# One semaphore increment for a group of VectorE instructions instead of one for each, in a graph network's edge passes

**Profiler page.** The page is one execution under the profiler, slowest core; times in us unless marked ns, Lnnn a source line. Parts: engine busy times, 40 slices in busy tenths (PEclk is TensorE's granted clock), DMA queues, the critical chain, the costliest instruction groups (busy, mean ns, idle before and its releaser), DMA issues. The chain is left out here.

```text
span 24558.4 us, 113573 instructions
## 1 busy us (share of the span) xinstructions
PE 4229.0 (17%) x22758; PEld 3216.6 (13%) x22758; DVE 11648.2 (47%) x32045; ACT 3105.6 (13%) x3839; POOL 11691.2 (48%) x12292
## 2 busy tenths in 40 slices
PE   1222234444440111112222211111100000000000
PEld 1111123333330100001111111111100000000000
DVE  4544454444446333333333355555645444565656
ACT  0110111111110111112222111111100000111111
POOL 5444434444442666654444544444465554544444
PEclk6555556666665555555555555555555555555555
DMA  1111111111115111111111122222222221222222
GB/s 60 38 38 35 39 47 43 43 43 43 43 40 204 47 49 48 52 43 43 43 43 43 44 74 80 75 82 72 76 58 57 60 63 58 86 97 89 97 95 83
DMA packets 546330, 1518.63 MB, mean 62 GB/s; under 512 B 263864, under 2 KB 264397, under 8 KB 494082
## 3 DMA queue, kind: packets, MB, share of 16 engines
q1 hardware_dynamic: 151550, 1028.87, 10.9%
q0 software_dynamic: 392160, 467.91, 8.9%
q10 hardware_dynamic: 2068, 16.12, 0.2%
HBM read 714.46 MB, written 803.57 MB: 62 GB/s over the span
## 5 line engine op out<-in xcount | busy, mean ns | idle before, releaser
L923 POOL DMA_INDIRECT rows<-tab,idx x6656 | 6291.9, 945 | 5757.6 <-DVE logits L1593 2639.5
L571 POOL DMA_INDIRECT moved_rows<-recs,sidx x1664 | 1618.0, 972 | 2367.4 <-DVE sidx L685 1869.1
L1226 DVE TENSOR_TENSOR_SCAN rows<-held,last,rows 128x64 f32<-128x64 f32 (+1 forms) x4992 | 1422.2, 336 | 2053.5 <-issue 1900.5
L923 POOL DMA_INDIRECT rows<-in_x,idx x1664 | 1588.3, 955 | 1694.4 <-DMA idx<-src_d 1194.9
L923 POOL DMA_INDIRECT rows<-sums,idx x1664 | 1569.9, 943 | 1594.9 <-DMA idx<-sedge 1095.4
L1613 DVE TENSOR_TENSOR_SCAN DN<-XB,last,VB 128x52 f32<-128x52 f32 x4096 | 1065.4, 313 | 1303.5 <-issue 1303.3
L1613 DVE TENSOR_TENSOR_SCAN DN<-XB,last,PB 128x52 f32<-128x52 f32 x4096 | 1046.2, 312 | 1183.3 <-issue 1119.1
L2033 DVE TENSOR_TENSOR_SCAN own<-keep_p,lastu,own 128x64 f32<-128x64 f32 x1690 | 544.7, 345 | 1208.6 <-issue 1197.4
L654 DVE CUSTOM_DVE_ANT_0 junk<-pV,ohh 128x98 f32<-128x98 f32 x1664 | 425.3, 256 | 1378.2 <-remote 1111.5
L1580 DVE TENSOR_TENSOR_SCAN H<-logits,H,neg_d 128x52 f32<-128x52 f32 x4096 | 903.2, 303 | 197.0 <-DMA klast<-dst_d 119.8
L986 PE MATMUL dist_ps<-dist_w,a3T 65*128 65x512 f32 x416 | 392.7, 1099 | 3260.0 <-ACT a3T L1010 2528.6
(11 more groups left out here) (416 smaller groups left out, 16421.4 us busy)
## 6 DMA issues: line engine op xcount, KB each, us to landing
sums<-DN SPq DMA_DIRECT2D x64, 3328.0 KB
sums<-rows SPq DMA_DIRECT2D x52, 2048.0 KB
rows<-tab,idx POOLq DMA_INDIRECT x6656
maxes<-H SPq DMA_DIRECT2D x64, 1664.0 KB
spread<-zeros SPq DMA_DIRECT2D x52, 1040.0 KB
own<-spread SPq DMA_DIRECT2D x26, 2080.0 KB
dists<-Y SPq DMA_DIRECT2D x104, 512.0 KB
recs<-sums SPq DMA_DIRECT2D x26, 2048.0 KB, 16.2
```

What stands on the lines that cost most here:

```text
L571: pool.indirect_dma_start(moved_rows if fill else rec, bass.IndirectOffsetOnAxis(ap=idx[b][:, j:j + 1], axis=0), recs[b][:, j, :], None).t ...
L923: pool.indirect_dma_start(rows[b][:, j, :], None, table, bass.IndirectOffsetOnAxis(ap=idx[b][:, j:j + 1], axis=0)).then_inc(rows_in[b], 16)
L1226: dve.tensor_tensor_scan(rows[b][:, :, f], k, rows[b][:, :, f], last[:, f:f + 1], ALU.mult, ALU.add).then_inc(scanned, 1)
```

**Starting point.**

- time, median of three runs: 24,517.51 us
- the three runs: 24,562.23, 24,517.51, 24,517.41 us
- span of the profiled execution: 24,558.4 us (the page gives no other time of it)
- busy: PE, PEld, DVE, ACT, POOL: 4,229.0, 3,216.6, 11,648.2, 3,105.6, 11,691.2 us
- instructions: 113,573
- mean granted TensorE clock: 0.548

**Reference program.**

```
x = layernorm(x + hypergraph(x, (src, dst)))           # L0: two convolutions
x = layernorm(x + edge_softmax(x, edge_attr_64))       # L1
x = layernorm(x + cosine(x, edge_weight, ...))         # L2
x = layernorm(x + distance_softmax(x, edge_attr_3))    # L3
```

```
# L0, twice: nodes to hyperedges (mean by dst), back to nodes (mean by src)
e   = B_inv * segment_sum((x @ W)[src], dst);  out = D_inv * segment_sum(e[dst], src) + b
# L1: softmax over the edges of a node, for each feature
eh  = edge_attr_64 @ W_fcr.T;  a = segment_softmax(eh, dst)
out = relu(segment_sum(a * ((h)[src] + eh), dst) + h @ loop_W)
# L2: edges weighted by the cosine of their ends, summed by src
# L3: logits = w1[dst] - w2[src] + d;  out = segment_sum(softmax(logits) * (w3[src] + d), dst)
#     d is a learned embedding of edge_attr_3: two matmuls with layer norm and gelu
```

**Modification.** Groups of DVE instructions increment their semaphore once, with the last one. All waits on these semaphores already stood for whole groups; their numbers are divided by the size of the group. It touches the one-hot tiles of the degree count (`ready`, four to one), the sort's one-hot tiles (`ohr`, two to one) and reverse scans (`tail`, 65 to one), the scans of `sum_pass` and `moved_pass` (`scanned`, 64 to one), of the softmax passes (`hs`, 64 to one; `summed`, 128 to one) and of L2 (`filled`, 65 to one; `scanned`, 64 to one). Instructions, their order, DMAs and buffers stay.

```diff
@@ Counting.dve and .pe
-                    dve.tensor_tensor(oh[:, :, :], v, u, ALU.is_equal).then_inc(self.ready, 1)
+                    t = dve.tensor_tensor(oh[:, :, :], v, u, ALU.is_equal)
+                t.then_inc(self.ready, 1)
...
-                pe.wait_ge(self.ready, (n + 1) * 4)
+                pe.wait_ge(self.ready, n + 1)
@@ sort_edges
-                        dve.tensor_tensor(dst[b][:, 4 * g:4 * g + 4, :], v, u, ALU.is_equal).then_inc(ohr, 1)
+                        t = dve.tensor_tensor(dst[b][:, 4 * g:4 * g + 4, :], v, u, ALU.is_equal)
+                    t.then_inc(ohr, 1)
...
-                                                   ALU.mult, ALU.add).then_inc(tail, 1)
+                                                       ALU.mult, ALU.add)
                     if g == NGP - 1:
-                        dve.wait_ge(tail, (ch + 1) * (F + 1))
+                        t.then_inc(tail, 1)
+                        dve.wait_ge(tail, ch + 1)
@@ sum_pass (moved_pass, similarity_pass's filled and scanned, softmax_pass's hs in the same way)
-                        sp.wait_ge(scanned, (i * 2 + b + 1) * F)
+                        sp.wait_ge(scanned, i * 2 + b + 1)
...
                     for f in range(F):
-                        dve.tensor_tensor_scan(rows[b][:, :, f], k, rows[b][:, :, f], last[:, f:f + 1],
-                                               ALU.mult, ALU.add).then_inc(scanned, 1)
-                    dve.wait_ge(scanned, (ch + 1) * F)
+                        t = dve.tensor_tensor_scan(rows[b][:, :, f], k, rows[b][:, :, f], last[:, f:f + 1],
+                                                   ALU.mult, ALU.add)
+                    t.then_inc(scanned, 1)
+                    dve.wait_ge(scanned, ch + 1)
@@ softmax_pass
-                                                       last[:, s_ * F + f:s_ * F + f + 1], ALU.mult, ALU.add).then_inc(summed, 1)
-                    dve.wait_ge(summed, (ch + 1) * 2 * F)
+                                                           last[:, s_ * F + f:s_ * F + f + 1], ALU.mult, ALU.add)
+                    t.then_inc(summed, 1)
+                    dve.wait_ge(summed, ch + 1)
```

More of the change, by code:

```diff
@@ L626, in digits @@
                     if not zero(i):
-                        dve.wait_ge(ohr, ch * 2 * NGP - 2 * NGP)
+                        dve.wait_ge(ohr, ch * NGP - NGP)
                     dve.tensor_scalar(di[:, 0, :], raw[b][:, 0, :], P - 1, None, ALU.bitwise_and).then_inc(dg, 1)
@@ L699, in fill_part @@
                             v = ec[:, ::-1] if f == F else recs[b][:, ::-1, f]
-                            dve.tensor_tensor_scan(recs[b][:, ::-1, f], nxp[:, ::-1], v, after[:, f:f + 1],
-                                                   ALU.mult, ALU.add).then_inc(tail, 1)
+                            t = dve.tensor_tensor_scan(recs[b][:, ::-1, f], nxp[:, ::-1], v, after[:, f:f + 1],
+                                                       ALU.mult, ALU.add)
                     if g == NGP - 1:
-                        dve.wait_ge(tail, (ch + 1) * (F + 1))
+                        t.then_inc(tail, 1)
+                        dve.wait_ge(tail, ch + 1)
                         dve.tensor_copy(after[:, :], recs[b][:, 0, 0:F + 1]).then_inc(kept, 1)
@@ L731, in turn @@
                         pe.wait_ge(tev, ch * NGP + g - 1)
-                    pe.wait_ge(ohr, (ch * NGP + g + 1) * 2)
+                    pe.wait_ge(ohr, ch * NGP + g + 1)
                     for t in range(4):
@@ L1361, in _ @@
                     for f in range(F):
-                        dve.tensor_tensor_scan(rows[b][:, 0:w, f], kc, rows[b][:, 0:w, f], last[:, f:f + 1],
-                                               ALU.mult, ALU.add).then_inc(scanned, 1)
-                    dve.wait_ge(scanned, (n + 1) * F)
+                        t = dve.tensor_tensor_scan(rows[b][:, 0:w, f], kc, rows[b][:, 0:w, f], last[:, f:f + 1],
+                                                   ALU.mult, ALU.add)
+                    t.then_inc(scanned, 1)
+                    dve.wait_ge(scanned, n + 1)
                     dve.tensor_copy(last[:, 0:F], rows[b][:, w - 1, 0:F]).then_inc(carried, 1)
@@ L1520, in fades @@
                     if not (isinstance(i, int) and i == 0 and b == 0):
-                        act.wait_ge(summed, ch * 2 * F)
+                        act.wait_ge(summed, ch)
                     act.activation(low, XB[:, :, :], ACT.Relu, scale=-1.0).then_inc(t1, 1)
@@ L1579, in step @@
                     for f in range(F):
-                        dve.tensor_tensor_scan(Hh[:, 1:TS + 1, f], l[:, :, f], k, Hh[:, 0, f:f + 1],
-                                               ALU.max, ALU.add).then_inc(hs, 1)
-                    dve.wait_ge(hs, (ch + 1) * F)
+                        t = dve.tensor_tensor_scan(Hh[:, 1:TS + 1, f], l[:, :, f], k, Hh[:, 0, f:f + 1],
+                                                   ALU.max, ALU.add)
+                    t.then_inc(hs, 1)
+                    dve.wait_ge(hs, ch + 1)
                     if not first:
@@ L1588, in step @@
                     if not first:
-                        dve.wait_ge(summed, ch * 2 * F)
+                        dve.wait_ge(summed, ch)
                     if one:
@@ L1999, in store @@
                 def store(ch):
-                    sp.wait_ge(scanned, (ch + 1) * F)
+                    sp.wait_ge(scanned, ch + 1)
                     sp.dma_start(cols(sums_s[0:EP, :], ch), tmp[:, :, :]).then_inc(stored, 16)
@@ L2032, in step @@
                     for f in range(W_):
-                        dve.tensor_tensor_scan(u[:, :, f], k, u[:, :, f], lastu[:, f:f + 1], ALU.mult, ALU.add).then_inc(filled, 1)
-                    dve.wait_ge(filled, (ch + 1) * W_)
+                        t = dve.tensor_tensor_scan(u[:, :, f], k, u[:, :, f], lastu[:, f:f + 1], ALU.mult, ALU.add)
+                    t.then_inc(filled, 1)
+                    dve.wait_ge(filled, ch + 1)
                     dve.tensor_copy(lastu[:, :], u[:, T - 1, :]).then_inc(carried, 1)
@@ L2057, in step @@
                     for f in range(F):
-                        dve.tensor_tensor_scan(tmp[:, :, f], k, tmp[:, :, f], last[:, f:f + 1], ALU.mult, ALU.add).then_inc(scanned, 1)
-                    dve.wait_ge(scanned, (ch + 1) * F)
+                        t = dve.tensor_tensor_scan(tmp[:, :, f], k, tmp[:, :, f], last[:, f:f + 1], ALU.mult, ALU.add)
+                    t.then_inc(scanned, 1)
+                    dve.wait_ge(scanned, ch + 1)
                     dve.tensor_copy(last[:, :], tmp[:, T - 1, :]).then_inc(carried, 1)
```

4 lines of the change are left out of this document (2 added, 2 removed).

**Forecast.** No engine is full; POOL and DVE take turns in a chain of waits, with 5,520 us of scan idle in question. All terms were 0, sum 0 us, so about 24,515 us, range 23,900 to 24,820.

**Outcome.** The edit saved 0.7% of the run time.

The changed kernel takes 24,355.83 us (median of four runs, 24,349.84 to 24,361.93) against 24,523.32 us for the kernel before in the same set (24,517.41 to 24,562.23). The ratio is 0.993, with a 95% interval of 0.9916 to 0.9944: faster by 167 us, by more than the 0.2% that separates a change from none. The profiled execution has a span of 24,347.9 us; the profiled one of before (span 24,558.4 us) was the slowest of its set, so the two traces differ by 210 us, some 40 us more than the medians.

What follows compares the result with a forecast made beforehand.

Steps and rivals of the forecast that it cites:

- small gain: Scan groups: late group end (440 us, 24,080 us) or part of a scan's fixed time (560 us at most, 23,950 us); chance 0.12.
- the two mechanisms: Copies released late by queued increments (440 us), or increments lengthening each DVE scan itself (560 us at most).
- Outside the slow stretch: DVE scans running at 0.243 us, not slowed by a gather burst: dropping increments gains 0 us.
- The bound of 560 us: Most that 18,700 free-running DVE scans could gain if each increment cost 0.03 us, all on the path.
- Nothing is added, moved or reordered: Whole kernel: instructions, DMAs, buffers and queues stay and each waiter is released by the same last instruction; no term in us.
- Inside the stretch: Scans some 18 us into a gather burst, one every 1.40 us: dropping increments gains 0 us.
- The price is for an instruction: During gather bursts 1.40 us is paid per instruction, not per increment, as PE's matmuls without increments show; gain 0.
- if increments filled something up, the stretch would begin after a number of them: Conv1d and L2 chunks: slowing begins 18 and 19 us after the first gather, after 36 and over 64 scans; gain 0.
- The end of a group: Copies after scan groups (L1229) start 8.78 us late, 440 us idle in two passes; one increment gains 0.
- One-hots and reverse scans: L321's tiles wait for slowed PE; L639 and L700 in the sort aren't what its scatter bursts await: 0 us.
- Increments are the throttle: Scans would run at free pitch everywhere: 3,010 us less, about 21,500 us; half form 2,330 us; together 0.18.
- Slower: Conv1d: a later-seen lone increment makes every chunk take POOL's long wait, 255 us more, about 24,770 us; chance 0.11.

Runs made afterwards that it cites:

- The L2 runs: Two runs against the kernel before, each giving one of L2's two scan groups a single increment: 24,289.78 us (64 scans, L2058) and 24,306.36 us (65 scans, L2033).
- `scanned`: Kernel before with only L2's second group (L2058, 64 scans) cut to one increment: 24,289.78 us, against 24,345.26 us for the kernel before.
- `filled`: Kernel before with only L2's first group (L2033, 65 scans) cut to one increment: 24,306.36 us, against 24,345.26 us for the kernel before.
- `summed`: Kernel before with only the softmax passes' sums (L1613, 128 scans a chunk) cut to one increment: 24,516.44 us, 47 us under the kernel before.
- the repeated kernel before: The kernel before, unchanged, profiled once more in the set of the two L2 part runs: 24,345.26 us.

**Why the prediction came out as it did.**

The time lies inside the range (23,900 to 24,820) and on the side that had 0.30, but the likeliest case, no change within 24,468 to 24,567, is not what happened. It is the "small gain", which had 0.12, and neither of the two mechanisms that I gave for it. That the range holds the time is luck: its lower end came from those two.

**Outside the slow stretch: 0, right.** 64 scans take 15.58 us either way. The bound of 560 us was far too wide. The Trainium skill (VectorE: DVE Perf Modes, section The DRAIN you can't avoid) reports of eight copies that an increment after each costs nothing extra, and the 15.58 us agree. The 26.3 ns that the Trainium skill gives for each of TensorE's increments (TensorE: Matmul & The Clock Gate, section The cost: per-tile semaphore tail) doesn't hold for these scans of DVE outside a burst, although 631 us less was the estimate by it.

**"Nothing is added, moved or reordered": wrong, and worth about 75 us.** The instructions on the engines stay, but 294 register instructions go, and with them the place in L3's loop at which DVE waits for code (74.8 us before, none after). The prediction had no term for it.

**Inside the stretch: 0 was wrong too.** The first half of its argument held: PE pays 1.40 us without an increment, and the scans have kept their 1.05 us gaps with none. "The price is for an instruction" needs one correction, since an instruction that only steps a semaphore pays 39 ns at most. The second half, "if increments filled something up, the stretch would begin after a number of them", failed. I compared two passes, 18 and 19 us with 36 and over 64 scans behind them, and took the times as equal. The effect is 0.8 us in 20, too small for a comparison of two unlike passes. The L2 runs say that increments do count; without gathers there is no stretch at all. With fewer increments the stretch begins a little later (about three more scans of an L2 chunk at 0.24 instead of 1.40 us, and 53 / 26 = 2.0 us of the chunk) and a burst's followers are released sooner. Prices by one run each: 26 us / 1,638 = 16 ns (`scanned`) and 41 / 1,664 = 25 ns (`filled`). `summed` in L3 leaves (45 - 30) / 4,064 = 4 ns, which is within the scatter of a pass.

**The end of a group: 0, right.** The copies still wait 220.1 and 211.8 us. One increment was as late as 64.

**One-hots and reverse scans: 0, right as far as it shows.** conv0d's pass went from 3,279 to 3,277 us. The sort was 9 us shorter, but it differs by 13 us among three runs in which it is the same.

**The rivals.** "Increments are the throttle" is refuted by the timeline after: one increment, the same gaps. "Slower" is refuted too: conv1d's pass is 3 us shorter. That conv0d, conv1d and L1 gained little would fit waits there that other work ends, PE's in L1 above all; no run tested it. Nor was the code moved alone, with the increments left as they were, so L1's 26 us and conv1s's 10 stay unassigned.

**What stays open.** What fills up is not in the trace. It isn't the gathers' own transfers: the packets of a gather end 2.1 us after its issue at the burst's start and at its end (0.00 to 2.11 us and 78.78 to 80.88 us in an L2 burst of the repeated kernel before). Gathers 13 to 22 of that burst take 2.5 to 6.6 us, while a load and a store of 2 MB each run beside them, but the stretch goes on long after they are back at 2.1 us. The Trainium skill (NOTIFIC — the notification-queue block, section 7.1 Overflow: three behaviours, one of which stalls the engine) states that the inside of the block which writes notification records pushes back on what feeds it rather than lose a record, and that this can stall an engine. That would fit a price for engine instructions and a small one for semaphore steps. But all times here come with the spans of their execution, and no run shows the stretch, or its absence, in an execution without records; whether the 17% of the fills are to be had there is open too. Whether a pure delay would do what the fills do was not tried either.

**What to carry to other kernels.**

When an engine's idle time is "issue" and its instructions come at a fixed odd pitch, look for what another engine does at that time, not for what the slow instructions carry: the edit of 24,000 increments was worth 0.7%, about 75 us of it by moved code, and the five fills behind each gather 17%. When an idle time on "issue" stands at one place in every round of a loop and moves with the number of instructions ahead of it, look at the code packets before you put a price on the edit. An effect of a few per cent on when something begins can't be read from two different loops of one trace; take one loop, and change one thing in it. Time both kernels in one set: the kernel before alone moved by 0.9% between sets.

**What the runs showed of the hardware that I had not expected.**

- In a burst of indirect gathers every 1.25 us, the instructions of DVE and PE come mostly one in 1.40 us from some 20 us on, though the gathers land 2.1 us after issue at its start and at its end. At 8 gathers in a chunk there is no stretch. With five fills behind each gather DVE's stall is gone, and POOL's gathers are held instead: 1.33 us apart in the median, 1.44 in the mean.
- Without fills POOL's gathers keep their 1.25 us in the stretch. With one fill of 0.12 us behind each, they come 1.4 to 2.8 us apart there.
- By one run each, an increment on a DVE scan cost 16 and 25 ns in L2's bursts; in a free group 64 of them cost nothing (15.58 us with 64 and with one). One on an instruction of its own cost 39 ns at most.
- In L3's loop, whose code is loaded anew in each round, DVE waits for packets of it: in the kernel before it went on 1.83 to 1.89 us after a packet of 8,192 bytes began. The wait is 5.2 us there, and 4.2, 3.2 and 0 us in kernels that execute 24, 146 and 294 instructions less.
- The kernel before took 24,343 to 24,563 us in different sets (its two profiles show granted clocks of 0.548 and 0.551).
